# Another order of VectorE's instructions in the attention half of a fused attention and mixture-of-experts kernel

### What is the reference?

```python
def _L0_xattn_ref(k, v, q, ssm_kernel, D, head_dim):      # k = v = ctx, q = layernorm(x)
    kv = jnp.einsum('bhil,bhjl->bijhl', k_, v_)           # 32 heads of 8 channels
    kv_f = jnp.fft.rfft(kv, n=fft_size)
    kernel_f = jnp.fft.rfft(ssm_kernel, n=fft_size)
    y = jnp.fft.irfft(kv_f * kernel_f, n=fft_size)[..., :L]
    out = y + kv * D[None, None, None, :, None]
    out = jnp.einsum('bijhl,bhil->bjhl', out, q_)
...
def _L0_ffn_ref(hidden_states, router_w, gate_w, up_w, down_w):
    logits = x @ router_w.T
    probs = jax.nn.softmax(logits.astype(jnp.float32), axis=-1)
    rw, sel = jax.lax.top_k(probs, TOP_K)                 # 4 of 32 experts
    rw = rw / jnp.sum(rw, axis=-1, keepdims=True)
    def body(acc, expert):
        gw, uw, dw, e = expert
        w_tok = jnp.sum(jnp.where(sel == e, rw, 0.0), axis=-1)
        h = jax.nn.silu(x @ gw.T) * (x @ uw.T)
        y = h @ dw.T
        return (acc + w_tok[:, None] * y, None)
...
x = x + _L0_xattn_ref(ctx_2048, ctx_2048, _layernorm(x, axis=-1), L0_xattn_ssm_kernel, L0_xattn_D, 8)
x = x + _L0_ffn_ref(_layernorm(x, axis=-1), L0_ffn_router_w, L0_ffn_gate_w, L0_ffn_up_w, L0_ffn_down_w)
```

### What was edited?

VectorE's four additions of a head become four functions. Those of head 0 are placed between head 1's products of the first bank pair; those of head 1 between the top-k steps of tile i-2, which move behind head 1's last product, with `mark_chosen` last in the tile. The reciprocal for layer norm 1 is made one tile further ahead. `one_hot` reads the expert numbers 0 to 31 from a copy in PSUM, and ScalarE runs `exp_top` ahead of `make_xn2`.

```diff
...
+        p_iota = p_small[:, 3 * E:4 * E]
...
@@ -824,9 +825,10 @@
                     deviation1(i + 2)
                 if is_at_least(i, 1):
                     deviation2(i - 1)
-                    make_xn2(i - 1, (m - 1) % XN_RING)
                 if is_at_least(i, 2) and has_next(i):
                     exp_top(i - 2)
+                if is_at_least(i, 1):
+                    make_xn2(i - 1, (m - 1) % XN_RING)
                 if isinstance(i, int) and i == FIRST - 1:
                     for arrived in s_x:
                         act.wait_ge(arrived, 16)
@@ -975,23 +977,29 @@
                                 view(Y, pair * 2 * BANK + HALF * HC, [[0, 2], [BANK, 2], [1, B * HALF]]),
                                 q_part(par, hp, pair, HALF, [[HALF, 2], [QB, 2 * B], [1, HALF]]), ALU.mult).then_inc(s_prod, 1)
 
-            def sum_head(i, hp):
-                def slots(first, count):
-                    return terms[hp][:, :, first * HD:(first + count) * HD]
-
+            def slots(hp, first, count):
+                return terms[hp][:, :, first * HD:(first + count) * HD]
+
+            def quarter(i, hp):
                 dve.wait_ge(s_prod, (i * HPT + hp + 1) * NPB)
-                v.tensor_tensor(slots(4, 4), slots(0, 4), slots(4, 4), ALU.add).then_inc(s_quarter, 1)
+                v.tensor_tensor(slots(hp, 4, 4), slots(hp, 0, 4), slots(hp, 4, 4), ALU.add).then_inc(s_quarter, 1)
+
+            def half(i, hp):
                 dve.wait_ge(s_quarter, i * HPT + hp + 1)
                 hold(dve, s_dve_held)
-                v.tensor_tensor(slots(4, 2), slots(4, 2), slots(6, 2), ALU.add).then_inc(s_half, 1)
+                v.tensor_tensor(slots(hp, 4, 2), slots(hp, 4, 2), slots(hp, 6, 2), ALU.add).then_inc(s_half, 1)
+
+            def whole(i, hp):
                 dve.wait_ge(s_half, i * HPT + hp + 1)
                 hold(dve, s_dve_held)
-                v.tensor_tensor(slots(4, 1), slots(4, 1), slots(5, 1), ALU.add).then_inc(s_whole, 1)
+                v.tensor_tensor(slots(hp, 4, 1), slots(hp, 4, 1), slots(hp, 5, 1), ALU.add).then_inc(s_whole, 1)
+
+            def finish(i, hp):
                 if is_at_least(i, 1):
                     dve.wait_ge(s_attn_rows, i)
                 dve.wait_ge(s_whole, i * HPT + hp + 1)
                 hold(dve, s_dve_held)
-                v.tensor_tensor(attnT[:, :, hp, :], slots(4, 1), slots(8, 1), ALU.add).then_inc(s_attn, 1)
+                v.tensor_tensor(attnT[:, :, hp, :], slots(hp, 4, 1), slots(hp, 8, 1), ALU.add).then_inc(s_attn, 1)
 
             def add_x(i):
 
@@ -1022,7 +1030,7 @@
             def one_hot(i, m):
                 dve.wait_ge(s_index_f, i + 1)
                 hold(dve, s_dve_held)
-                v.tensor_tensor(hot[:, :, :], expert_iota[:, :].unsqueeze(1).broadcast_to([P, TOPK, E]),
+                v.tensor_tensor(hot[:, :, :], p_iota.unsqueeze(1).broadcast_to([P, TOPK, E]),
                                 xn2[:, m, EXPERT:EXPERT + TOPK].unsqueeze(2).broadcast_to([P, TOPK, E]), ALU.is_equal).then_inc(s_one_hot, 1)
 
             def mark_chosen(i):
@@ -1071,16 +1079,18 @@
             v.tensor_tensor(taps_sb[:, P - 1:P], taps_sb[:, P - 1:P], skip_sb[:, :], ALU.add).then_inc(s_taps, 1)
             v.memset(terms[0][:, :, :], 0.0).then_inc(s_terms0, 1)
             reciprocal(0, mv1, s_std1, s_ln1)
+            dve.wait_ge(s_xn1, 1)
+            reciprocal(1, mv1, s_std1, s_ln1)
             v.memset(terms[1][:, :, :], 0.0).then_inc(s_terms0, 1)
             dve.wait_ge(s_terms0, HPT)
             dve.wait_ge(s_setup, SETUP)
+            v.tensor_copy(p_iota, expert_iota[:, :]).then_inc(s_iota, 1)
+            dve.wait_ge(s_iota, 1)
 
             def body(i, m):
                 par = m % 2
                 before, before2, before3 = (is_at_least(i, n) for n in (1, 2, 3))
                 straight(i, par, 0, 0)
-                if has_next(i):
-                    reciprocal(i + 1, mv1, s_std1, s_ln1)
                 wrapped(par, 0, 0)
                 opposite(par, 0, 0)
                 if before3:
@@ -1092,28 +1102,36 @@
                 opposite(par, 0, 1)
                 if before3:
                     keep_rows(i - 3, (m - 3) % XN_RING)
-                sum_head(i, 0)
+                quarter(i, 0)
+                straight(i, par, 1, 0)
+                half(i, 0)
+                wrapped(par, 1, 0)
+                whole(i, 0)
+                opposite(par, 1, 0)
+                finish(i, 0)
                 if before:
                     add_x(i - 1)
+                straight(i, par, 1, 1)
+                wrapped(par, 1, 1)
+                opposite(par, 1, 1)
+                if not isinstance(i, int) or i < NT - 2:
+                    reciprocal(i + 2, mv1, s_std1, s_ln1)
+                quarter(i, 1)
                 if before2:
                     find_max(i - 2)
-                straight(i, par, 1, 0)
+                half(i, 1)
                 if before2:
                     find_index(i - 2)
-                wrapped(par, 1, 0)
+                whole(i, 1)
                 if before2:
                     index_to_float(i - 2, (m - 2) % XN_RING)
-                opposite(par, 1, 0)
+                finish(i, 1)
                 if before2:
                     one_hot(i - 2, (m - 2) % XN_RING)
-                straight(i, par, 1, 1)
+                if before:
+                    reciprocal(i - 1, mv2, s_std2, s_ln2)
                 if before2:
                     mark_chosen(i - 2)
-                wrapped(par, 1, 1)
-                opposite(par, 1, 1)
-                if before:
-                    reciprocal(i - 1, mv2, s_std2, s_ln2)
-                sum_head(i, 1)
             over_tiles(dve, body)
             add_x(NT - 1)
             pick_rows(NT - 3)
```

More of the change, by code:

```diff
@@ L218, in build @@
         s_quarter, s_half, s_whole = sem("s_quarter"), sem("s_half"), sem("s_whole")
-        s_index_f = sem("s_index_f")
+        s_index_f, s_iota = sem("s_index_f"), sem("s_iota")
         s_max, s_index, s_one_hot = sem("s_max"), sem("s_index"), sem("s_one_hot")
```

### Where does the old version spend its time?

The page is one execution under the profiler, slowest core; times in us unless marked ns, Lnnn a source line. Parts: engine busy times, 40 slices in busy tenths (PEclk is TensorE's granted clock), DMA queues, the critical chain, the costliest instruction groups (busy, mean ns, idle before and its releaser), DMA issues.

```text
span 648.8 us, 15082 instructions
## 1 busy us (share of the span) xinstructions
PE 551.2 (85%) x2882; PEld 464.3 (72%) x2883; DVE 486.6 (75%) x1293; ACT 389.6 (60%) x852; POOL 315.4 (49%) x343
## 2 busy tenths in 40 slices
PE   4898788888888888527999999999999999999980
PEld 2567566666666766416988888888888888888860
DVE  3888989999999899466767887777777777667730
ACT  4356556765656645713767776676767666766640
POOL 6745667776767673430233543342424352434332
PEclk9999899989998999558999999999999999999995
DMA  5557675565556543226789999989989799979665
GB/s 192 171 159 269 239 226 195 193 205 174 205 175 206 190 178 131 115 108 210 223 221 264 271 268 262 226 244 219 260 217 294 186 256 231 266 206 268 112 129 65
DMA packets 55365, 133.50 MB, mean 206 GB/s; under 512 B 6369, under 2 KB 10593, under 8 KB 51233
## 3 DMA queue, kind: packets, MB, share of 16 engines
q1 hardware_dynamic: 26448, 71.84, 32.9%
q0 software_dynamic: 16640, 38.28, 27.1%
q10 hardware_dynamic: 12240, 22.98, 11.6%
HBM read 79.75 MB, written 53.33 MB: 205 GB/s over the span
## 4 chain that ended last, share of the span: by engine, by line
PE 22%; issue 9%; DVE 6%; DMA 6%; ACTq 5%; ACT 4%; DVEq 2%; POOLq 1%; POOL 1%
PE Y L659 11%; PE bank L686 7%; DMA out<-kv,row_now 6%; DVE w_gu L1058 3%; ACT w_gu L796 3%; PE Y L649 2%; ACTq L873 2%; PE bank L679 1%; DVEq L1229 1%; ACT kv L870 1%; POOL out L510 1%; POOLq L503 1%; ACTq L802 1%; DVE hidT L1211 1%; ACTq L890 0%
## 5 line engine op out<-in xcount | busy, mean ns | idle before, releaser
L510 POOL DMA_INDIRECT out<-kv,row_now x80 | 129.9, 1624 | 224.8 <-DMA out<-kv,row_now 128.0
L659 PE MATMUL Y<-w_gu,xtT 128*128 x960 | 188.1, 345 | 2.2 <-DVE w_gu L1058 1.2
L547 PE MATMUL Y<-kv,toep 128*128 128x288 f32 x640 | 174.7, 426 | 3.3 <-DVE terms L974 1.8
L659 PEld LDWEIGHTS Y<-w_gu,xtT 128*128 128x128 f32 x960 | 164.1, 189 | 4.9 <-issue 4.1
L547 PEld LDWEIGHTS Y<-kv,toep 128*128 128x128 f32 x640 | 122.1, 198 | 37.9 <-issue 3.7
L686 PE MATMUL bank<-w_dn,hidT 128*128 x400 | 126.4, 418 | 10.1 <-issue 4.7
L462 POOL TENSOR_TENSOR kv<-ctx_sb 128x256 f32<-128x256 f32 x128 | 97.6, 793 | 28.0 <-DMA ctx_sb<-ctx_t 27.8
L480 POOL DMA_INDIRECT slot_rows<-xn,row_u x64 | 65.8, 1028 | 70.4 <-DVE row_u L1052 52.7
L686 PEld LDWEIGHTS bank<-w_dn,hidT 128*128 128x128 f32 x400 | 66.6, 188 | 22.4 <-issue 17.0
L1058 DVE TENSOR_TENSOR w_gu<-raw,w_gu (+1 forms) x64 | 58.6, 956 | 27.0 <-ACT w_gu L796 26.3
L1207 DVE TENSOR_TENSOR xtT<-Y,xtT 128x512 fp32r<-128x512 f32 x81 | 55.8, 689 | 27.9 <-ACT xtT L856 27.9
(11 more groups left out here) (136 smaller groups left out, 751.4 us busy)
## 6 DMA issues: line engine op xcount, KB each, us to landing
raw<-weights SPq DMA_DIRECT2D x32, 1024.0 KB, 5.8
kv<-slot_rows ACTq DMA_DIRECT2D x85, 264.0 KB, 6.0
toep<-taps_d SPq DMA_DIRECT2D x32, 256.0 KB, 3.7
slot_rows<-pad_rows SPq DMA_DIRECT2D x8, 792.0 KB, 5.3
ctx_sb<-ctx_t SPq DMA_DIRECT2D x32, 192.0 KB, 2.7
out<-xr SPq DMA_DIRECT2D x16, 256.0 KB, 5.2
raw<-down_rest SPq DMA_DIRECT2D x32, 128.0 KB, 6.4
slot_rows<-pad_rows SPq DMA_DIRECT2D x6, 528.0 KB, 5.0
```

Of the source, the lines that this page charges most:

```text
L510: g.indirect_dma_start(out=out[:, :], out_offset=bass.IndirectOffsetOnAxis(ap=row_now[u][:, 0:1], axis=0), in_=yt[u][:, :], in_offset=None ...
L547: mm = nc.tensor.matmul(Y[:, lo, 0:NPAIR], toep[par * HPT + hp][:, (lo - m) * P:(lo - m + 1) * P], kv[par * HPT + hp][:, m, :], start=(m = ...
L659: return nc.tensor.matmul(o, xtT[u % 2][x_part][:, c * P:(c + 1) * P], w_gu[w_part][:, bass.ds(slot, 1), c * GU:(c + 1) * GU].rearrange("p ...
```

### How fast was the old version?

| what | value |
|---|---|
| median of 3 executions | 658.88 us (653.25 to 666.33) |
| profiled execution, its own time | 650.46 us |
| span of the profiled execution | 648.8 us |
| VectorE busy, whole span | 486.6 us (75%) |
| TensorE busy, whole span | 551.2 us (85%) |
| VectorE busy, 60 to 260 us | 185.04 of 200 us |
| granted clock of TensorE, 60 to 260 us | 0.96 |
| L968 `wrapped`, L974 `opposite`, mean of one | 540 ns, 277 ns |
| L989 third addition of a head, mean of one | 502 ns |
| L1008 max, L1020 index to float, L1033 mark_chosen, mean of one | 191 ns, 381 ns, 362 ns |
| L1040 one-hot times rank (one operand in PSUM, 128x128), mean of one | 262 ns |
| VectorE waiting for TensorE's convolution (L961), 60 to 260 us | 1.3 us |

### Did it help?

Change in run time: +13.0%.

The changed kernel takes 742.52 us (median of 4; 740.86 to 759.02) against 662.61 us for the kernel before beside it: 1.130 times as long, with a 95% interval of 1.125 to 1.136. It is slower by about 80 us where 21 us were forecast. One execution of the kernel before (687.6 us) and one of the changed kernel (759.02 us) were disturbed; the ratio leaves them out, so it is not the quotient of the two medians.

What follows compares the result with a forecast made beforehand. A loop through `mark_chosen`, `rank`, the convolutions and head 1's additions bounds the tile at about 17.7 us, 2 more than now. 13 tiles lose some 26 us, about 5 come back: 659 + 21 is 680 us, between 662 and 695.

Steps and rivals of the forecast that it cites:

- the loop at 17.7 us a tile: From `rank` through TensorE's convolutions and VectorE's second pair to `mark_chosen`: both halves and two handovers, 2 us a tile more.
- Head 1's first two additions at 1.3 and 1.0 us: In VectorE's half of the loop, after the second pair's products: first two of four additions, 1.3 + 1.0 + 0.5 + 0.5 us.
- TensorE at the mean clock of before, 0.96: TensorE's half of the loop, from `rank` to head 1's last convolution plus 14 passes: 11.6 us, or 12 at mean clock.
- the forecast's 26: Loss in us from the longer loop over 13 tiles, from tile 3 on; first tiles and shorter additions give back about 5.
- The one-hot: On VectorE: 745 ns may come near the 262 ns of its neighbour that reads PSUM.
- the gaps between dependent additions: On VectorE: gaps of 3.7, 3.7 and 5.7 us in 12.7 tiles, which the change gives back.
- the wait for xn1: On TensorE: 2.21 us a tile of standing, which the earlier reciprocal takes away.
- The experts' half: The part of the kernel with the experts, forecast to stay as it was.
- The way to 637 us: `rank` waits little, loop under 15 us, VectorE saves about 1.5 us over 16 tiles; faster by over 2% had chance 0.12.

### Why was the prediction right in direction and wrong in size?

**The main cause, which the prediction had.** It said that `mark_chosen` at the end of VectorE's tile holds up TensorE's `rank`, which stands ahead of the convolutions that VectorE needs next, and that this closes a loop longer than the old tile. In the changed kernel TensorE waits about 7.7 us at `rank` in every tile and VectorE then 4.3 to 5.9 us for the convolution, and a tile takes 22.9 us instead of 15.7. Moving only `mark_chosen` to the end in the kernel before gave 721.5 us, 1.095 times as long, or 56 us more. Moving only `rank` behind the next two convolutions in the changed kernel gave 672.8 us in place of 742.5, so 70 of the 80 us went. The order of these two is the main cause of the 80 us. The rest of the change makes the loop longer: with `mark_chosen` alone moved VectorE's part of it, from head 1's last products to the next `rank`, took 6.1 us and the tile 20.3; with head 1's additions and the top-k steps in their new places too it took 9.1 us and the tile 22.9.

**The size, which it missed.** The forecast was 680 us (662 to 695) and the result 742.5 us. It took the loop at 17.7 us a tile, 12 on TensorE and 5.6 on VectorE. In the tile from 149.58 to 173.11 us, 23.5 us long, TensorE's half took 14.4 us (to 163.98) and VectorE's 9.1. The two mis-sized terms:

- *Head 1's first two additions at 1.3 and 1.0 us*, their means in the old order. They measured 2.62 and 3.02 us, 3.3 us more, because GpSimd's products now start 164.55 - 163.98 = 0.6 us after the last products of head 1 begin, in step with the loop in each tile looked at. With GpSimd's products left out the additions took 1.23 and 0.69 us, the tile 19.0 us, and the attention half ended 44 us earlier. The old mean was one over both heads, of which head 0's additions mostly ran alone (1.23 and 0.69 us) and head 1's met GpSimd in part, as two lines of the kernel before show for one tile (below); in a loop that GpSimd's own start hangs on, they met fully in every tile read (2.59 to 2.62 and 3.02 us).

```profile
134.45 1.52 DVE L983 TENSOR_TENSOR terms<-terms 128x1024 f32<-128x1024 f32 x1
136.12 1.30 DVE L986 TENSOR_TENSOR terms<-terms 128x512 f32<-128x512 f32 x1
```

The Trainium skill's "SBUF — State Buffer", section "Who interferes with whom", has a VectorE instruction with two SBUF inputs contend with a GpSimd instruction that reads SBUF, one of them blocked until the other is done. The trace agrees that one stands while the other works: the addition started at 165.37 ended 1.1 us after GpSimd's four products did (166.90), about its whole length alone, and GpSimd's next one took 1.44 us instead of about 0.5.

- *TensorE at the mean clock of before, 0.96*, which put 0.4 us on a tile for the clock. The 14 passes behind `rank` took 6.26 us at a granted clock of 0.56, mostly the 1.2 GHz level, after 7.7 us of standing; they took 3.50 us at 1.00 before, so this term measured 2.8 us in this tile (in the others the passes took 4.9 to 6.6 us). With TensorE given repeated convolutions in that wait, so that it stood 0.5 us, the passes were back at 3.5 us and the kernel took 716.6 us, with 7.3 us more work a tile. The Trainium skill's "TensorE: Matmul & The Clock Gate", section "HAM oscillation — how this bites in real kernels", describes this for a matmul loop that waits for a DMA: the wait in each turn throttles the engine and the next burst starts slow, again in every turn. The trace agrees, with a wait for VectorE in place of the DMA: 7.7 us of standing, then 0.56. The prediction took its clock from a kernel in which this wait did not exist.

With GpSimd's products left out and the wait filled with repeated convolutions in one kernel, the tile is 16.6 us, 0.9 more than the old 15.7. So, as an estimate, the bare loop would have cost about 12 us over 13 tiles, less than the forecast's 26, and these two amplifiers 6.3 us a tile, about 82 us; the attention half grew by 87.6 us in all. The forecast was thus too high for the loop as such and far too low for what came with it.

**Terms that held.** The one-hot fell from 745 to 283 ns; the gaps between dependent additions fell from 13.1 us in all to under 1 us; the wait for xn1 went. The gaps of head 0 and the wait for xn1 bought nothing that can be seen: VectorE waits for TensorE in every tile anyway, and the wait for xn1 was gone too where only `mark_chosen` was moved. The one-hot and the gaps of head 1 lie in VectorE's part of the loop, so the new order saves some tenths of a us there (in the kernel with `mark_chosen` alone moved each of these gaps was 0.15 us), far less than the longer additions cost. The experts' half stayed within 5 us (352.8 to 357.8 us); with the same code it took 354.6 to 361.8 us in the other runs with 80 tiles, so the 5 us say nothing of the change. The way to 637 us (by its own terms 659 less 24, so 635), in which `rank`'s wait turns out short, did not come: the wait was 7.7 us.

**What stays open.** With `rank` moved back the tile was still 17.0 us and not 15.7: `rank` still waited 1.1 us, two layer-norm results came 0.4 and 0.6 us late behind it, and the six passes after them took 3.1 us, at a granted clock of 0.52, where in the changed kernel they took 1.6 us at full speed. No run takes these apart. Whether VectorE's new order pays when `mark_chosen` stands early was not tried.

### What carries over to other kernels?

Before moving a short instruction to the end of an engine's turn, find who waits for it and what that engine has queued behind the wait: here 0.36 us of work, moved about 5 us, cost some 56 us, since TensorE runs in order and the next convolutions stood behind it. When a forecast turns from a saturated engine to a loop of waits, don't take the loop's durations from means of the old schedule: ask again which clock each piece will have after its new wait, and which engine will start beside it in every turn.

### What did the runs show of the hardware?

- More work made the kernel faster: 30 extra matmul passes a tile in TensorE's wait took 742.5 us to 716.6 us. A fill of 18 passes, which left it standing 3.3 us, did not shorten the kernel (742.3 us): the next 14 passes took 5.0 to 6.6 us in eight of nine tiles (granted clock 0.60 in one of them) and 3.64 us in the ninth. With 1.05 us of standing left (GpSimd's products left out) they ran at full speed, 3.64 us.
- In the changed kernel VectorE did not get in between GpSimd's instructions. The addition at 168.14 us is listed 0.13 us ahead of GpSimd's four products, and yet it ended at 171.16 us, 0.6 us after the fourth. A 0.69 us addition took 3.02 us. It is not always so: with `mark_chosen` alone moved, two additions begun among the same four products took 1.44 and 0.88 us, and GpSimd's four took 3.80 us instead of 2.35. No run shows what decides between the two.
- The two effects were additive to about 0.1 us of a tile (3.9 and 2.5 us alone, 6.3 us together). They lie in different halves of one loop, which would explain it.
